# Loading part of the transposed hidden rows during the last attention tile, and one of four expert loads from another DMA queue

## The edit

In the last query tile, SyncE waits for key tile 27 (`kt_T[NKT - 5]`) and for the stores of h of the 15 query tiles before, and then issues transposes of the first 3584 rows of chunks 3 to 7. After attention it transposes the other 512 rows of each chunk. In the output stage, piece 2 of the four of every tile is loaded from ScalarE's queue, with semaphores of its own, where it was on GpSimd's; the wait for the end of the expert stage moves from the head of ScalarE's stream to its first load of h.

```diff
+    HFCH = {3: "hf1", 4: "hf2", 5: "hf3", 6: "hfm", 7: "hf0"}
+    EHF = (NKT - 4) * 128 if NKT >= 8 else 0
...
+        if qt == NQ - 1 and EHF > 0:
+            wait("sync", "sT", kt_T[NKT - 5])
+            wait("sync", "h0", P_cnt["h0"])
+            wait("sync", "h1", P_cnt["h1"])
+            for c in range(3, NCH):
+                dma("sync", HFCH[c], B[:, c * S: c * S + EHF],
+                    hsp_d[0:EHF, c * 128:(c + 1) * 128], transpose=True)
...
     for c in range(3, NCH):
-        hf_done[c] = dma("sync", hfch[c], B[:, c * S:(c + 1) * S],
-                         hsp_d[:, c * 128:(c + 1) * 128], transpose=True)
+        hf_done[c] = dma("sync", hfch[c], B[:, c * S + EHF:(c + 1) * S],
+                         hsp_d[EHF:, c * 128:(c + 1) * 128], transpose=True)
...
-    wait("scalar", "sT", p4_T_done)
...
         wait("gpsimd", "sT", it_free_T[slot])
+        wait("scalar", "sT", it_free_T[slot])
         for c in range(4):
-            qn = "sync" if c < 2 else "gpsimd"
+            qn = ("sync", "sync", "scalar", "gpsimd")[c]
...
             if c < 2:
                 ig_ld[slot] = dma("sync", "ig%d" % slot, dst, src_ap)
+            elif c == 2:
+                ic_ld[slot] = dma("scalar", "ic%d" % slot, dst, src_ap)
             else:
                 ib_ld[slot] = dma("gpsimd", "ib%d" % slot, dst, src_ap)
...
-        wait("scalar", "sT", ht2_free[hslot])
+        wait("scalar", "sT", max(ht2_free[hslot], p4_T_done))
...
         wait("tensor", "ig%d" % slot, ig_ld[slot])
+        wait("tensor", "ic%d" % slot, ic_ld[slot])
         wait("tensor", "ib%d" % slot, ib_ld[slot])
```

More of the change, by code:

```diff
@@ L549, in build_nc @@
     wait("sync", "h1", P_cnt["h1"])
-    hfch = {3: "hf1", 4: "hf2", 5: "hf3", 6: "hfm", 7: "hf0"}
+    hfch = HFCH
     hf_done = {}
     for c in range(3, NCH):
-        hf_done[c] = dma("sync", hfch[c], B[:, c * S:(c + 1) * S],
-                         hsp_d[:, c * 128:(c + 1) * 128], transpose=True)
+        hf_done[c] = dma("sync", hfch[c], B[:, c * S + EHF:(c + 1) * S],
+                         hsp_d[EHF:, c * 128:(c + 1) * 128], transpose=True)
     LGW = min(512, QC)
@@ L840, in build_nc @@
     ib_ld = [0, 0, 0, 0, 0]
+    ic_ld = [0, 0, 0, 0, 0]
     hld_t = [0, 0, 0, 0]
-    wait("scalar", "sT", p4_T_done)
     def pe_pt(t):
```

## The computation

```python
qkv = x @ W_qkv + b_qkv
q, k, v = jnp.split(qkv, 3, axis=-1)
scores = jnp.einsum('bqd,bkd->bqk', q, k) * inv_sqrt_d
ctx = jnp.einsum('bqk,bkd->bqd', softmax(scores), v)
x = layernorm(x + ctx @ W_out + b_out)

grouped = x.reshape(x.shape[:-2] + (-1, 16, 1024))        # groups of 16 tokens
logits = jnp.einsum('...btd,des->...btes', grouped, controller) + tie   # 64 experts
perm = (logits == jnp.max(logits, axis=-3, keepdims=True))
sel = jnp.einsum('...btd,...btes->...besd', grouped, perm)
inner = relu(jnp.einsum('...besd,esdf->...besf', sel, f1) + bias)
inter = jnp.einsum('...besf,esfd->...besd', inner, f2)
out = jnp.einsum('...besd,...btes->...btd', inter, perm)
x = layernorm(x + out.reshape(x.shape))
```

## The kernel as it stood

| | |
|---|---|
| time, median of two runs | 2348.11 us (2345.6 to 2350.62) |
| time of the profiled execution | 2348.1 us |
| its span, slowest core (core 5) | 2346.5 us |
| spans of the eight cores | 2310.7 to 2346.5 us |
| TensorE busy | 1920.6 us (82%) |
| ScalarE, VectorE, GpSimd busy | 557.8, 516.6, 127.4 us |
| chain that ended last: TensorE, DMA, VectorE, SyncE's queue | 72%, 15%, 4%, 3% |
| DMA, mean over the span | 98 GB/s |

### One profiled run, no edit

The page is one execution under the profiler, slowest core; times in us unless marked ns, Lnnn a source line. Parts: engine busy times, 40 slices in busy tenths (PEclk is TensorE's granted clock), DMA queues, the critical chain, the costliest instruction groups (busy, mean ns, idle before and its releaser), DMA issues.

```text
span 2346.5 us, 34094 instructions; the slowest of 8 cores (2310.7 to 2346.5 us)
## 1 busy us (share of the span) xinstructions
PE 1920.6 (82%) x13216; PEld 1304.6 (56%) x13216; DVE 516.6 (22%) x840; ACT 557.8 (24%) x1121; POOL 127.4 (5%) x241
## 2 busy tenths in 40 slices
PE   0497899899399999999999999999359687877554
PEld 0243344488287777887777877777134544443221
DVE  0011001100101111001111011111242444433555
ACT  0121232222022222222222222222044444432000
POOL 2000000100000000000000000000002020213110
PEclk9998999999699999999999999999675656556777
DMA  9714431299700100001000010000636676777996
GB/s 135 108 36 74 73 70 46 65 119 116 106 19 28 41 28 23 15 19 41 28 28 16 19 35 28 28 19 1 141 113 201 194 220 195 221 204 239 306 306 223
DMA packets 234747, 230.49 MB, mean 98 GB/s; under 512 B 147488, under 2 KB 172064, under 8 KB 233760
## 3 DMA queue, kind: packets, MB, share of 16 engines
q0 software_dynamic: 21968, 84.03, 17.9%
q1 hardware_dynamic: 108688, 68.77, 11.6%
q10 hardware_dynamic: 103936, 75.52, 11.3%
HBM read 178.06 MB, written 92.27 MB: 115 GB/s over the span
## 4 chain that ended last, share of the span: by engine, by line
PE 72%; DMA 15%; DVE 4%; SPq 3%; issue 2%; another core or an unknown queue 2%; ACT 1%; DVEq 1%; ACTq 0%; POOL 0%; POOLq 0%
PE pb L133 62%; PE pb L130 10%; DMA arenaC<-hsp 5%; DMA y<-arenaF 3%; SPq L116 3%; DMA qsp<-qstage 2%; DMA arenaA<-xbf 1%; DMA arenaB<-f1b 1%; DVEq L142 1%; DMA xbf<-x 1%; DVE bnbuf L142 1%; DVE arenaA L140 1%; DVE arenaA L142 1%; DVE arenaC L142 1%
## 5 line engine op out<-in xcount | busy, mean ns | idle before, releaser
L133 PE MATMUL pb<-arenaA,arenaB 128*128 128x256 bf16 (+1 forms) x4032 | 582.9, 289 | 66.1 <-DMA arenaA<-qsp 42.1
L133 PE MATMUL pb<-arenaA,arenaC 128*128 128x256 bf16 x4120 | 540.7, 275 | 26.6 <-DVE arenaA L140 18.9
L133 PE MATMUL pb<-arenaA 128*128 128x512 bf16 x1856 | 461.1, 384 | 118.4 <-DMA arenaA<-xbf 90.6
L133 PEld LDWEIGHTS pb<-arenaA,arenaB 128*128 128x128 bf16 (+1 forms) x4032 | 416.0, 105 | 174.0 <-issue 120.1
L133 PEld LDWEIGHTS pb<-arenaA,arenaC 128*128 128x128 bf16 x4120 | 403.4, 98 | 81.2 <-issue 33.8
L140 ACT ACTIVATE arenaA<-pb,smalls 128x256 bf16<-128x256 f32 x512 | 241.2, 474 | 795.5 <-PE pb L130 763.1
L133 PEld LDWEIGHTS pb<-arenaA 128*128 128x128 bf16 x1856 | 179.8, 98 | 351.9 <-issue 162.1
L133 PE MATMUL pb<-arenaB 128*128 128x512 bf16 (+1 forms) x384 | 158.7, 501 | 84.8 <-DMA arenaC<-hsp 71.4
L142 DVE RECIPROCAL arenaF<-pb 128x256 f32<-128x256 f32 x16 | 28.1, 1758 | 884.5 <-PE pb L130 884.5
L130 PE MATMUL pb<-arenaA,arenaB 128*128 128x256 bf16 (+1 forms) x576 | 166.5, 289 | 0.0
L133 PE MATMUL pb<-arenaC 128*128 128x128 bf16 x896 | 97.0, 273 | 58.7 <-DMA arenaC<-hsp 45.8
(11 more groups left out here) (54 smaller groups left out, 941.9 us busy)
## 6 DMA issues: line engine op xcount, KB each, us to landing
intersp<-arenaB POOLq DMA_DIRECT2D x128, 256.0 KB, 3.4
arenaC<-hsp ACTq DMA_DIRECT2D x96, 256.0 KB, 3.9
arenaC<-hsp SPq DMA_DIRECT2D x64, 256.0 KB, 3.2
arenaB<-intersp SPq DMA_DIRECT2D x64, 256.0 KB, 10.8
arenaB<-intersp POOLq DMA_DIRECT2D x64, 256.0 KB, 8.5
y<-arenaF ACTq DMA_DIRECT2D x32, 512.0 KB, 9.2
xbf<-x POOLq DMA_DIRECT2D x4, 2048.0 KB, 22.1
qsp<-qstage ACTq DMA_DIRECT2D x64, 128.0 KB, 2.5
```

The lines of the kernel that those rows point to most:

```text
L133: e.matmul(o, l, r, start=st, stop=sp))
```

## Timing with the edit

The edit saved 0.81% of the run time.

The changed kernel takes 2329.03 us (median of 11 runs, 2322.7 to 2336.91) where the kernel before, run beside it, takes 2346.87 us (10 runs, 2341.16 to 2359.8). The medians lie 17.8 us apart. The ratio, which goes by all of these runs, is 0.9919, with a 95% interval of 0.9897 to 0.9942: 19.0 us less (0.0081 x 2346.87), with an interval of 13.6 to 24.2 us. The forecast was 2325 us; the time lies in its range, and the fall is somewhat smaller than the 24 us of its sum.

What follows compares the result with a forecast made beforehand. SyncE's transposes were taken to bound the stretch between attention and routing, full DMA engines the output stage. 2348 - 22 (early transposes) - 2 (output head) = 2324 us; predicted 2325 us, 8 times in 10 between 2311 and 2343.

Steps and rivals of the forecast that it cites:

- Nothing else is on the path there: Between attention's end and routing, SyncE's three transposes (4.60 us) and five changed ones (27.08 us) alone set the end.
- 22 us from the early transposes: Between attention and routing: seven eighths of five transposes move earlier, first logits group closes near 1664 instead of 1685.6.
- the five rests: Last eighth of the five changed transposes, left behind the last store: 3.4 us, perhaps 1 us for five extra starts.
- 2 us at the head of the output stage: Output stage's start: four of GpSimd's nine late expert loads can leave some 7 us earlier, worth about 2 us.
- No gain inside the output stage: Output stage: bytes stay the same and DMA share is 0.99 to 1.00 at 318 to 320 GB/s, so no gain.
- The way to end slower: Output stage: y store stretches from 9.2 to 12.3 us, giving back 42 us over 32 tiles, ending at 2366 us.

## Looking back

### Why the prediction was right, and where its sum was off

The main cause: between attention and routing the kernel stood still for the DMA transposes of the hidden rows, and the change does seven eighths of that work beside the last key tiles and the output projection. From attention's last matmul to the first complete logits group it was 41.6 us and is 21.4 us (medians of the eight cores); this is called the stretch below. In four runs with plain loads of the same pieces in place of the DMA transposes, the kernel with neither part of the change took 1.0000 of the time of the kernel before, with the early loads alone 0.9916, with the moved expert loads alone 1.0002, and with early loads of half the rows 0.9944. Beside the first of these, the stretch fell by 21.3 us with the early loads, 0.6 with the moved expert loads and 12.9 with half the rows; the ratios make it 19.9 us, none and 13.2 us of time. Time follows the stretch, and the stretch follows the number of rows left behind the last store.

**"Nothing else is on the path there": right.** What followed the first logits group took as long as before: routing 41.3 and 40.8 us, and head and output stage together 205.2 and 206.2. The fall of the stretch, 20.2 us, shows in the time as a whole, as far as its interval tells (13.6 to 24.2 us).

**22 us from the early transposes: right in kind, 20.2 measured.** The parts of the stretch, medians of the eight cores before and after, as SyncE's queue passes through them:

| | before | after | forecast for after |
|---|---|---|---|
| last store of h, from issue until SyncE goes on | 2.22 | 3.26 | as before |
| three transposes and the tie load | 5.39 | 5.75 | as before |
| the five changed transposes | 27.49 | 6.48 | 4.4 |
| from there to the end of the first group | 2.85 | 2.33 | 3 |

The term that was mis-sized is that of the five rests: an eighth of the rows was put at an eighth of the five transposes' time, 3.4 us, with 1 us for five more starts, and took 6.48. The time that was divided by eight, 27.08 us of SyncE's queue, was not that of the five alone. Ahead of them on the same queue stands the load of `tie`, 512 KB. The forecast named it, and its sum leaves it a microsecond at most (its issue holds the queue for a half). But it lands only 6.5 us behind its issue before and 6.1 after (core 5), when SyncE has been at the five transposes for 6.0 and 5.5 us.

The packet records of the traces show the same. The packets of SyncE's queue follow each other in the order of issue, overlapping a little: those of the three transposes, the 64 of the `tie` load, those of the five. By their ends (medians of the eight cores, us; the last three columns are kernels with plain loads in place of the transposes, with 4096, 2048 and 512 rows of each chunk behind the last store):

| | before | after | 4096 | 2048 | 512 |
|---|---|---|---|---|---|
| last packet of the three to last of the tie load | 3.42 | 2.76 | 2.78 | 2.74 | 2.83 |
| last packet of the tie load to last of the five | 23.98 | 3.74 | 26.42 | 13.08 | 3.02 |

So the rests' own packets took about what was forecast for them, and what did not shrink with the rows is the nearly 3 us of the `tie` load, which the forecast moved ahead with the seven eighths. A cost of each further transfer hardly shows: the plain loads go by their rows alone (half of 26.42 is 13.21, an eighth 3.30), and the five short transposes take 0.74 us more than an eighth of 23.98. No run took the `tie` load away or moved it; that it holds up the five is read from order and times.

The other microsecond is the last store of h. The early transposes were forecast to be over by 1649, before that store lands and about 4 us behind attention's last matmul; SyncE was through with them even a little earlier, 2.3 us behind it. What the forecast put at nothing is that their packets go on after that, into the store, which is issued 3.45 us behind the matmul: on the slowest core 1064 of their 17920 packets start after its issue (1655.15), and the last ends at 1657.24. That such packets hold the store up shows in the kernels with plain loads. With half of the rows early, the last early packet ended 8.6 to 10.2 us before the store was issued, on every core, and the store took 2.12 us (median), as with none early (2.11). With seven eighths early, seven cores had early packets left behind the issue, and there the store took 3.12 to 4.07 us; on the eighth the last of them ended 0.67 us before it, and the store took 2.10.

**2 us at the head of the output stage: wrong, it lost about as much.** The forecast was that expert loads which no longer stand behind GpSimd's wait start 7 us earlier, and that this is worth 2 us. They did start earlier: ScalarE issued four of them at 2128.51, where GpSimd began its loads behind the last expert store only at 2136.80. But the first output matmul waits for the one piece of its tile that comes from the last expert round, and that piece stayed on GpSimd's queue; the moved piece of the same tile had not stood behind the wait before either (GpSimd issued it at 2143.31, ahead of the wait that ended at 2149.30). The late piece took 6.34 us from GpSimd's issue to the matmul (2136.80 to 2143.14), where it was 3.67 before (2149.30 to 2152.97); the medians of the eight cores are 6.9 and 4.0 us. The head, from the last expert matmul to the first output matmul, grew from 12.7 to 15.3 us, and with plain loads and the expert loads moved alone from 13.0 to 15.8. The output stage behind it gave back 1.6 and 2.3 us. What was loaded early had not to be loaded later, and the sum stayed. That the early loads are what delays the late piece is read from order and landing times; no run took them away alone.

**No gain inside the output stage: right.** The DMA engines were full before and are full after (share 0.99 to 1.00, then 0.98 to 1.04, at 304 to 328 GB/s), and the queue move alone left the time as it was (ratio 0.9973 to 1.0030). The Trainium skill, page "DMA: Bandwidth & Descriptors", section "Issuing engines are not separate DMA queues", says that DMAs of the scalar, sync and gpsimd engines run on the same 16 DMA engines, and that issuing from several saves only the sequencer's time. The run with the queue move alone agrees, with 2364.53 us against 2365.01 without it.

**The way to end slower did not come.** It had the y store stretch from 9.2 to 12.3 us, because a third more bytes stand in its queue, and two y buffers then pace the tiles at 6.9 us instead of 5.5. The store took 8.6 us in the changed kernel, and 9.3 against 9.2 with the queue move alone; the tiles came every 5.6 us before and after (mean from the first y store to the last, median of the cores). The bytes of all queues together were the same in both kernels, and the engines full: here the landing time did not go by the bytes in the store's own queue.

### What to carry to other kernels

When one stage's last store is followed by a block of loads that the next stage waits for, see which of the rows have been in DRAM for long and whose place is already free: here seven eighths could be loaded beside the last 7 us of key tiles and the output projection, on a queue that was idle. Before dividing a queue's time by the rows, see from the landing times what else stands ahead on that queue: here nearly 3 us of it were another load, which stays. Have the packets of the early part end before the last store is issued, and not only their issue, or they delay the very store that the rest waits for (here by 1 us). Where the DMA share is already 1.0, moving loads between queues gave nothing, and loads that were issued early stood, by their order and landing times, in the way of the one that the next matmul needed.

### What the runs showed of the hardware

Turning cost nothing beside the pieces themselves. Plain loads of the same 256-byte pieces took the place of all transposes at 2365.01 us against 2364.44 (ratio 0.9974 to 1.0026). They too hold SyncE's queue for most of the time that they move: 24.6 us for five, where the five transposes held it for 27.5 (medians of the eight cores). The last packet ends 7.6 us after SyncE is through with issuing the plain loads, and 1.6 us after with the transposes, so a free queue does not mean that the data have moved. In both kernels the DMA engines are full at that time, at a rate well below the output stage's. The stretches view of core 5, first of the kernel before, then of the kernel with plain loads and no other change (from and to, length in us; PE, PEld, DVE, ACT, POOL busy us and instructions; clock, DMA share, GB/s):

```profile
1655.00:1680.00 25.00, 1.82 (x3) 0.38 (x3) 0.00 (x0) 0.00 (x0) 0.00 (x0) 0.50 1.07 214
```

```profile
1660.00:1685.00 25.00, 1.81 (x3) 0.38 (x3) 0.00 (x0) 0.00 (x0) 0.00 (x0) 0.50 1.12 205
```

That is 214 GB/s for the transposes and 205 for the plain pieces, at a DMA share over 1 (packets of one engine overlap in the records), against 318 to 320 GB/s at a share of 0.99 to 1.00 in the output stage of the kernel before.
